# Fourth layer of a graph network: strip-by-strip ends of each side, normalisation folded behind the convolution, ranges bounded from the weights

### What is the reference?

```python
def _hconv(x, node_idx, he_idx, W, b):          # node_idx = src, he_idx = dst
    x = x @ W
    he = segment_sum(x[node_idx], he_idx) * Binv[:, None]
    out = segment_sum(he[he_idx], node_idx) * Dinv[:, None]
    return out + b
def _bn(x, g, be):
    return (x - x.mean(axis=0)) * lax.rsqrt(x.var(axis=0) + EPS) * g + be

h = maximum(layernorm(x), 0)
h1 = _bn(relu(_hconv(h, edge, W1, b1)), g1, be1)     # 128 -> 256 features
h2 = _bn(relu(_hconv(h1, edge, W2, b2)), g2, be2)    # 256 -> 256
h3 = relu(_hconv(h2, edge, W3, b3))                  # 256 -> 128
out = x + h3
```

### What does the change do?

Everything lies in `fourth_layer`. The last five tiles of each side (`LAST_TILES`) and the first four of sides 1 to 7 (`FIRST_TILES`) are taken strip by strip: all tiles of the group for strip 0, then for strip 1, and so on. The turns of the next side stand between these strips. ScalarE alone copies out the strips of the even sides and makes the high parts, partly straight from the turn's bank. Side 0's layer norm works in pieces of 1, 3, 4, ... blocks in place of 4, 4, .... The first batch norm no longer rewrites its strips: its gain and offset are applied to the sums behind sides 3 and 5. Bounds worked out from the weights in side 0 replace the measured range, and the last linear step comes in two halves.

```diff
+PIECES0 = [(0, 1), (1, 3), (4, 4), (8, 4), (12, 4), (16, 4), (20, 4), (24, 1)]
+FIRST_TILES, LAST_TILES = 4, 5
 ...
+            def add_group(s, ks, after):
+                for m in range(STRIPS):
+                    if ks[0] == 0:
                         wait_taken(pe, before[s], m)
+                    for k in ks:
+                        if m == 0:
+                            ready_tile(s, k)
+                        product(s, k, m, 0)
+                        last = product(s, k, m, 1)
+                        if m == STRIPS - 1 and k < NB - 1:
+                            last.then_inc(freed, 1)
+                    if ks[-1] == NB - 1:
                         last.then_inc(summed, 1)
+                    if m in after:
+                        turn(*after[m])
+            def add_side(s, first, between, last_turns):
+                if s >= 1:
+                    add_group(s, range(FIRST_TILES), first)
+                for k in range(FIRST_TILES if s >= 1 else 0, NB - LAST_TILES):
+                    if k in between:
+                        turn(*between[k])
+                    ready_tile(s, k)
+                    for part in range(2):
+                        for m in range(STRIPS):
+                            last = product(s, k, m, part)
                     last.then_inc(freed, 1)
+                ...
+                add_group(s, range(NB - LAST_TILES, NB), last_turns)
+            def trailing(s):
+                return {m: (s, m - 1) for m in range(1, STRIPS)}
+            tail = {0: STRIPS - 1}
+            spaced = {4: 2, 7: 3, 10: 4, 13: 5, 16: 6}
-            add_side(0, {})
-            pe.wait_ge(inv_kept, 1)
-            turn(1, 0)
-            turn(1, 1)
-            add_side(1, two_ahead(1))
+            add_side(0, {}, {}, trailing(1))
+            add_side(1, {m: (1, g) for m, g in tail.items()}, {}, {})
-            linear(("hidden0", "hidden1"), [one], w1)
-            turn(2, 0)
-            turn(2, 1)
-            add_side(2, two_ahead(2))
+            for m in range(STRIPS):
+                wait_taken(pe, "hidden0", m)
+                linear(1, m, [one], w1)
+                if m in (1, 4):
+                    turn(2, m // 3)
+            add_side(2, {}, {k: (2, g) for k, g in spaced.items()}, trailing(3))
+            add_side(3, {m: (3, g) for m, g in tail.items()}, {4 + 2 * g: (4, g) for g in range(STRIPS)}, {})
+            add_side(4, {}, {}, trailing(5))
+            add_side(5, {m: (5, g) for m, g in tail.items()}, {}, {})
 ...
+            for k in range(2):            # last linear step, by halves
+                pe.wait_ge(folded, k + 1)
+                ...
+                for m, at, w in strips():
+                    last = pe.matmul(bank[m][:, 0:w], w3_scaled[:, k, :], wide[k][:, at:at + w], start=(k == 0), stop=(k == 1))
+                    if k == 1:
+                        last.then_inc(made, 1)
+                        if m in (2, 4):
+                            turn(6, m // 2 - 1)
+            add_side(6, {}, {k: (6, g) for k, g in spaced.items()}, trailing(7))
+            add_side(7, {m: (7, g) for m, g in tail.items()}, {}, trailing(8))
+            turn(8, STRIPS - 1)
 ...
+            def pass_on(s):               # ScalarE: copies out side s, high parts of side s + 1
+                take_side(s, 0)
+                take_side(s, 1)
+                for g in range(2, STRIPS):
+                    high_of_whole(s + 1, g - 2)
+                    take_side(s, g)
+                high_of_whole(s + 1, STRIPS - 2)
+                high_of_whole(s + 1, STRIPS - 1)
 ...
+            def level_and_split(s):       # VectorE
+                for g in range(STRIPS):
+                    dve.wait_ge(turned, turn_at(s, g) + 1)
+                    step(dve.tensor_tensor(out, blocks_of(turn_bank, count), wide_of(K["inv_in"][:, at:at + count], count), ALU.mult))
+                    dve.sem_inc(turn_taken, 1)
+                    low_part(s, g, out)
 ...
-                for m, at, w in strips():
-                    step(dve.tensor_scalar(two[o][:, at:at + w], two[o][:, at:at + w], moments[:, o, 0:1], rstd[:, o:o + 1], ALU.subtract, ALU.mult))
-                    dve.sem_inc(normed, 1)
+            def take_features(s, o):      # behind sides 3 and 5
+                for m, at, w in strips():
+                    dve.wait_ge(summed, STRIPS * s + m + 1)
+                    rows = two[o][:, at:at + w]
+                    step(dve.scalar_tensor_tensor(rows, bank[m][:, 0:w], gain[:, o:o + 1], inv_row[:, at:at + w], ALU.mult, ALU.mult))
+                    dve.sem_inc(dve_took, 1)
+                    step(dve.scalar_tensor_tensor(rows, reached[:, at:at + w], offset[:, o:o + 1], rows, ALU.mult, ALU.add))
+                    dve.sem_inc(affined, 1)
 ...
-            for m, at, w in strips():
-                wait_taken(dve, "last", m)
-                step(dve.tensor_reduce(peaks[:, 0, m:m + 1], one[:, at:at + w], AX.X, ALU.max))
-                step(dve.tensor_reduce(peaks[:, 1, m:m + 1], one[:, at:at + w], AX.X, ALU.min))
-            ...
-            for m, at, w in strips():
-                step(dve.tensor_scalar(one[:, at:at + w], one[:, at:at + w], inv_back[:, 0:1], None, ALU.mult))
-                dve.sem_inc(evened, 1)
```

More of the change, by code:

```diff
@@ L2741, with piece_of, turn_at, split_at @@
 STRIPS = 7
+PIECES0 = [(0, 1), (1, 3), (4, 4), (8, 4), (12, 4), (16, 4), (20, 4), (24, 1)]
+FIRST_TILES, LAST_TILES = 4, 5
+SPREAD1, SPREAD3 = 4096.0, 16384.0
+MOST_NORMED = 11.32
+MOST_LEVELLED = 56.0
 def strip_blocks(m):
     return 4 * m, min(4, NB - 4 * m)
[L2748 to L2755, removed]
-def bank_takes():
[L2761 to L2768, removed]
+def piece_of(k):
+    return [n for n, (at, count) in enumerate(PIECES0) if at <= k < at + count][0]
+def turn_at(s, g):
+    return STRIPS * (s - 1) + g
+def split_at(s, g):
+    return len(PIECES0) + turn_at(s, g) + 1
+def bank_takes():
+    by_act = [(use, m) for use in ("sum0", "hidden0", "hidden1", "sum2", "sum4", "wide0", "wide1", "last", "sum6") for m in range(STRIPS)]
+    by_dve = [(use, m) for use in ("sum1", "sum3", "sum5") for m in range(STRIPS)]
     return {key: n + 1 for n, key in enumerate(by_act)}, {key: n + 1 for n, key in enumerate(by_dve)}
@@ L2786, in fourth_layer @@
         whole = c.sb("whole", [P, 2, 4 * P])
[L2787 removed]
+        h, sq = (wide[0][:, k * 4 * P:(k + 1) * 4 * P].rearrange("p (b f) -> p b f", f=P) for k in range(2))
         mean, var, root = c.sb("mean", [P, NB]), c.sb("var", [P, NB]), c.sb("root", [P, NB])
@@ L2878, in turn, with ready_tile @@
                 last.then_inc(turned, 1)
-            def add_tile(s, k):
+            def ready_tile(s, k):
                 n = s * NB + k
-                if k % 4 == 0:
+                if s == 0:
+                    pe.wait_ge(split, piece_of(k) + 1)
+                elif k % 4 == 0:
                     pe.wait_ge(split, split_at(s, k // 4))
                 pe.wait_ge(loaded[n % RING], (n // RING + 1) * 16)
[L2885 to L2889, removed]
-                        wait_taken(pe, before[s], m)
-                    last = pe.matmul(bank[m][:, 0:w], z2[s % 2][:, k, part, :], tile[:, n % RING, at:at + w],
-                                     start=(k == 0 and part == 0), stop=(k == NB - 1 and part == 1))
-                    if k == NB - 1 and part == 1:
-                        last.then_inc(summed, 1)
-                if k < NB - 1:
-                    last.then_inc(freed, 1)
@@ L2898, in add_side @@
[L2898 to L2920, removed]
@@ L2922, in two_ahead, with product @@
-            def two_ahead(s):
-                return {4 * g: [(s, g + 2)] for g in range(STRIPS - 2)}
+            def product(s, k, m, part):
+                _, at, w = strips()[m]
+                return pe.matmul(bank[m][:, 0:w], z2[s % 2][:, k, part, :], tile[:, (s * NB + k) % RING, at:at + w],
+                                 start=(k == 0 and part == 0), stop=(k == NB - 1 and part == 1))
+            def add_group(s, ks, after):
+                for m in range(STRIPS):
+                    if ks[0] == 0:
+                        wait_taken(pe, before[s], m)
+                    for k in ks:
[6 more added lines that the diff above has]
+                    if ks[-1] == NB - 1:
+                        last.then_inc(summed, 1)
+                    if m in after:
+                        turn(*after[m])
@@ new lines, in linear @@
+            def linear(o, m, ins, w):
+                _, at, width = strips()[m]
+                for k, rows in enumerate(ins):
+                    last = pe.matmul(bank[m][:, 0:width], w[:, k, o * P:(o + 1) * P], rows[:, at:at + width],
+                                     start=(k == 0), stop=(k == len(ins) - 1))
+                last.then_inc(made, 1)
[3 more added lines that the diff above has]
+            spaced = {4: 2, 7: 3, 10: 4, 13: 5, 16: 6}
@@ L2939, in _ @@
[L2939 to L2949, removed]
```

(228 more changed lines are left out.)

158 lines of the change are left out of this document (72 added, 86 removed).

### What does the profiler show before the change?

How to read it: one execution, slowest core, us unless ns; L and a number is a source line. 1 busy time by engine, 2 the same in 40 slices (tenths; PEclk the granted TensorE clock), 3 DMA queues, 4 the chain that set the end, 5 groups by cost and what they waited for, 6 DMA issues and landing times. The chain is left out here.

```text
span 4131.4 us, 43148 instructions
## 1 busy us (share of the span) xinstructions
PE 1476.6 (36%) x10533; PEld 919.2 (22%) x10533; DVE 2895.0 (70%) x5612; ACT 1411.7 (34%) x3645; POOL 1886.4 (46%) x1844
## 2 busy tenths in 40 slices
PE   4242011100000000003655523122220698999988
PEld 3241011100000000002222212111110595444444
DVE  6886999855877789887888766678788676222131
ACT  1555021105566578340111112444454652100011
POOL 0147777447777710006777743777776410000000
PEclk8575555555555555556877756555555899999999
DMA  3000000047666610002233323788886356767745
GB/s 152 15 7 4 1 1 1 1 132 206 194 192 194 190 37 0 0 0 49 82 102 92 103 64 127 237 265 256 257 264 178 121 165 242 287 240 280 275 143 191
DMA packets 214988, 552.39 MB, mean 134 GB/s; under 512 B 46173, under 2 KB 112770, under 8 KB 213995
## 3 DMA queue, kind: packets, MB, share of 16 engines
q0 software_dynamic: 99984, 272.83, 23.2%
q1 hardware_dynamic: 114779, 277.01, 19.5%
HBM read 484.10 MB, written 65.63 MB: 133 GB/s over the span
## 5 line engine op out<-in xcount | busy, mean ns | idle before, releaser
L2891 PE MATMUL fourth_bank<-fourth_tile,fourth_z 128*128 128x512 f16 (+1 forms) x2800 | 559.7, 361 | 19.8 <-DVEq L3052 10.1
L2250 POOL DMA_INDIRECT heads_got<-rec,heads_slot x416 | 479.0, 1151 | 134.8 <-issue 87.1
L1774 POOL DMA_INDIRECT sum_got<-rec,sum_slot x416 | 439.3, 1056 | 134.5 <-issue 86.8
L1371 POOL DMA_INDIRECT blend_got<-rec,blend_slot x416 | 401.3, 965 | 135.8 <-issue 122.2
L1112 POOL DMA_INDIRECT table<-edges_record,edges_place x391 | 394.3, 1008 | 130.4 <-issue 118.5
L1471 PE MATMUL blend_count<-blend_mov,blend_stat 128*128 x1100 | 291.4, 407 | 228.4 <-DVE blend_stat L1426 208.1
L218 PE MATMUL edges_p_key<-kept_ident,edges_key_row 128*128 128x128 f32 x4 | 1.1, 428 | 977.7 <-DVEq L176 977.7
L2891 PEld LDWEIGHTS fourth_bank<-fourth_tile,fourth_z 128*128 128x128 f16 x2800 | 261.5, 99 | 311.8 <-issue 15.0
L1856 DVE TENSOR_TENSOR first_y<-first_y,sum_got 128x516 f32 x416 | 291.3, 700 | 33.8 <-DVE sum_got L1834 11.6
L1425 DVE TENSOR_SCALAR blend_mov<-built_iota_low,built_low 128x800 f16 x550 | 251.3, 457 | 60.7 <-issue 51.1
L2364 DVE TENSOR_TENSOR third_a_y<-third_a_y,heads_got 128x520 f32 x416 | 287.3, 691 | 1.3 <-DVE third_a_y L2364 0.2
(11 more groups left out here) (674 smaller groups left out, 4295.8 us busy)
## 6 DMA issues: line engine op xcount, KB each, us to landing
fourth_tile<-cs SPq DMA_DIRECT2D x100, 800.0 KB, 4.4
fourth_tile<-ct SPq DMA_DIRECT2D x100, 800.0 KB, 4.3
ct<-blend_cst SPq DMA_DIRECT2D x20, 1000.0 KB
heads_counts<-ct SPq DMA_DIRECT2D x25, 800.0 KB, 8.4
cs<-heads_flipped SPq DMA_DIRECT2D x25, 800.0 KB, 5.2
attend_cnt<-ct SPq DMA_DIRECT2D x50, 256.0 KB, 2.9
sort_low_wide<-low SPq DMA_DIRECT2D x4, 3136.0 KB, 21.8
attend_cnt<-ct SPq DMA_DIRECT2D x25, 288.0 KB, 4.4
```

What stands on the lines that cost most here:

```text
L1371: pool.indirect_dma_start(got[:, t % KEPT, :], None, rec_dram, bass.IndirectOffsetOnAxis(ap=slot[:, t:t + 1], axis=0)).then_inc(gathered[p ...
L1774: pool.indirect_dma_start(got[:, t % (HELD * PART), :], None, rec_dram, bass.IndirectOffsetOnAxis(ap=slot[:, t:t + 1], axis=0)).then_inc(g ...
L2250: pool.indirect_dma_start(got[:, buf, r, :], None, rec_dram, bass.IndirectOffsetOnAxis(ap=slot[:, t:t + 1], axis=0)).then_inc(gathered[buf ...
L2891: last = pe.matmul(bank[m][:, 0:w], z2[s % 2][:, k, part, :], tile[:, n % RING, at:at + w], start=(k == 0 and part == 0), stop=(k == NB - ...
```

### How long did it take before?

| | value |
|---|---|
| median of 3 executions | 4141.05 us (4140.84 to 4142.78) |
| the profiled execution's own time | 4133.07 us |
| its span | 4131.4 us |
| busy in the span: PE / DVE / ACT / POOL | 36% / 70% / 34% / 46% |
| fourth layer, from the first instruction of its own to the end | 3453 to 4131 us, the last 16% of the span |
| PE busy from 3500 to 3600 us | 97.10 us of 100, at granted clock 1.00, DMA 322 GB/s at a busy share of 0.87 |
| PE busy from 3900 to 4000 us | 86.51 us of 100, at granted clock 0.90, DMA 137 GB/s |

### Did it help?

The edit saved 1.2% of the run time.

The changed kernel took 4093.24 us (median of four executions, 4090.16 to 4095.6) against 4141.91 us for the kernel before on the same chip: 48.7 us less, a ratio of 0.9882 with a 95% interval of 0.9867 to 0.9896.

A forecast was written before the change was run, and what follows sets the result against it. TensorE was taken to bound the fourth layer, losing time between sides. Gains of 34 us waits, 12 half clock, 3 end, 1 or 2 first piece and 3 turns, less 4 stalls, gave net 50: 4091 us, range 4080 to 4104.

The forecast's parts named there:

- the end of the layer: From the first output turn at 4118.56 to the last at 4126.8, the end should shrink by 3 us.
- The sum: Fourth layer: waits, half clock, end, first piece and cheaper turns, less remaining stalls, give a net gain of 50 us.
- Its first term: Between the sides: turn, split, fold and range waits make 31 us, with three behind paired turns 34.
- Its second: After gaps between the sides TensorE ran at half clock: 12 us over five such places.
- smaller first piece of the layer norm: Side 0: a one-block first piece (3.3 us against 6.3 for four blocks) gives 1 or 2 us.
- cheaper turns: Some turns formerly in gaps become cheaper, worth 3 us.
- stalls that remain: Set against the gain: the seventh turn's wait, the two turns of side 6 and others, 4 us.
- VectorE and ScalarE just keep up: Under the strips: their part of one turn takes some 2.4 us with hand-overs, against about 2.1 us of matmuls.
- The mechanism: Copy-out, turn, levelling and split, in series between sides, go under the last five tiles' strips, about 2.1 us each.
- The strongest way to the other side: Ring buffers come free in lumps: each of seven boundaries waits up to 11 us, 77 in all, giving 4168 us; not expected.

### Why was the prediction right, and wrong at the end of the layer?

**The main cause.** The changed kernel is 48.7 us faster because TensorE, which sets the end in the fourth layer, no longer stands idle and then at half clock between the sides. Its waits between the sides fell from 34.0 us (12.5 and 10.1 for turns and splits, 4.3 for the fold, 4.1 for the range, 3.0 between sides 3 and 4) to 1.7. At the end of the layer they grew from 3.2 to 9.7, so that both together fell by 25.8. The places at half clock cost 12.4 us before (first tiles of 5.51, 5.51, 5.02 and 4.56 us where 2.74 is usual, and a linear step of 13.77 where 10.97 is) and have gone. With 2.2 us less waiting for the first products (6.7 before, 4.5 after), that is 40.4 of the 45.9 us by which the layer's own stretch became shorter. About 2 us more are five turns that stood at half clock (0.84 to 1.09 us where 0.61 is usual); the rest wasn't assigned.

**The sum** forecast a gain of 50 us and 4091 us; measured were 48.7 and 4093.24. That it came so near is in part luck, as the layer itself became only 45.9 us shorter between the two traces. Its first term, 34 us of waits between the sides, is what the trace before holds (34.0). Its second, 12 us of half clock, was 12.4. For the smaller first piece of the layer norm it gave 1 or 2 us; with pieces of four put back, in one execution, the stretch grew by 1.2. For cheaper turns it gave 3 us; those five turns give about 2. Against these it set 4 us of stalls that remain; they were 11.4 us, and 9.7 of them stood at the end.

**The step that failed is the end of the layer.** The prediction said that VectorE and ScalarE just keep up with the strips, and that the end should shrink by 3 us. For the turns between the sides this held: they wait 0.37 us once a boundary. For the output turns it didn't. From the first product of side 7 to the end of the span the kernel before took 84.0 us and the changed one 85.5, so the end grew by 1.5 us where 3 less were forecast (and 1.8 of the 84.0 were the half clock of its first tile). The prediction costed the operations and not their order on VectorE: the addition that gives the turn's bank back stood behind a weighting that waits for the strip TensorE has just summed, so each strip put its weighting, the addition and the hand-overs in TensorE's way, 1.83 us at a time for four full strips and less for the last two, 9.7 in all. With the addition put ahead of the weighting, and nothing else changed, these waits fell to 1.8 us and the layer became 8.4 us shorter. The engines could keep up; the order forbade it. The total stayed within its range all the same, because this term was small.

**The mechanism was told too simply.** The prediction put the gain down to steps put under the strips. Three parts could be told apart. Leaving the rewriting of the batch norm and the measured range out of the kernel before, with no strip order at all, took 16.9 us off the layer, 2.6 of them by a tile that happened to run at full clock in that execution. Putting the turns behind the sides in the changed kernel gave back 7.2 us. Undoing the groups of four and five tiles as well gave back 12.8 more: 7.7 in sides 2 to 5 and 4.9 in sides 6 and 7. The largest wait among these, 4.7 us, lies at a passage that has no turn: behind side 3 VectorE now has two steps a strip, 0.90 us apart, which the folded normalisation brought there, and the two products of a strip of one tile, 0.60 us, are too short to cover them. So folding and grouping depend on each other, and these amounts don't add up to the gain. About 10 us in the stage of the second and last linear step (44.1 us in the kernel before with the passes left out, 34.0 in the changed one) belong to the halves, the earlier fold and the earlier turns together. In the trace with the passes left out they stand as 4.3 us of waiting for the fold, 2.7 for a turn and its split, and 2.4 of half clock in the last linear step; which of the three edits removes which wasn't taken apart.

**The strongest way to the other side didn't come.** It was that ring buffers coming free in lumps would leave TensorE without tiles. The lumps are there: a tile took 5.9 to 6.1 us from issue to landing, 4.3 to 4.4 before. But TensorE waited for no tile in the changed kernel, and the queue moved 350 GB/s at a share of 0.88 in the busiest of the five stages.

### What carries over to other kernels?

Order work by output strip at both ends of a long accumulation when what follows is a chain over several engines; the group must be long enough for the slowest step of that chain, on both sides of the boundary. In such a pipeline read the order of each in-order engine as well as its durations: an operation that gives a buffer back must not stand behind one that waits for the very engine that wants the buffer. And measure a change in one stage by that stage's own stretch when the others vary.

### What did the runs show of the hardware?

The same idle time didn't always cost the clock, as the first tiles of side 1 and side 5 before the change show, and that of side 5 with the batch norm's rewriting and the measured range left out (third row):

```profile
3534.27 2.88 PE L2891 MATMUL fourth_bank<-fourth_tile,fourth_z 128*128 128x512 f16 x14 [1.68 <-DVEq L3052]
...
3847.44 5.51 PE L2891 MATMUL fourth_bank<-fourth_tile,fourth_z 128*128 128x512 f16 x14 [1.68 <-DVEq L3052]
...
3863.52 2.88 PE L2889 MATMUL fourth_bank<-fourth_tile,fourth_z 128*128 128x512 f16 x14 [1.68 <-DVEq L3050]
```

Before sides 1 and 5 TensorE waited alike (1.2 and 1.7 us around four transpositions), yet the first tile took 2.88 us in one case and 5.51 in the other; with the passes left out, the same tile of side 5 took 2.88 us behind the same waits. The granted clock was 1.00 in the first and third tile and 0.50 in the second; of the two levels these are 2.4 and 1.2 GHz. The Trainium skill, page "TensorE: Matmul & The Clock Gate", Part 1, says that the activity monitor runs free of the kernel, so that the place where the clock changes varies. These rows fit that: between those two executions 2.6 us of half clock came and went in one place. So a count of half-clock places, read from one trace, is a count for that execution. Three traces of the changed order agree that it leaves none in sides 2 to 5: these took 281.6 us in the changed kernel, with the addition moved and with the pieces of four put back.

Layers that the change doesn't touch varied by up to 20 us from execution to execution (the fourth layer began between 3454.0 and 3473.7 us), while stages of equal code within the fourth layer agreed within 0.5 us (the first linear step took 11.7 us in all five kernels that share it, sides 6 and 7 took 158.1 and 157.6 us in the two with equal code there).
